# GpSimd's two column copies behind VectorE's divisions, and another order of the twelve turned chunks ahead of the exponential sums

## Chip, cores and metric

The kernel runs on the eight cores of one Trainium2 chip, each core with two of the sixteen images and no traffic between cores. The metric is the device time of the slowest core, in microseconds. Three runs of the kernel before took 454.93 to 455.51 us, with a median of 455.12 us.

## What is computed

`x` is 16 images of 56 x 56 tokens with 32 channels. Three layers follow one another, each with a residual:

```python
x = x + L0_conv_ref(_gn(x), ...)      # shifted-window attention, 7 x 7 windows, 4 heads
t = _to_tokens(x)                      # 3136 tokens of 32 channels in each image
t = t + L1_attn_ref(_ln_t(t), ...)     # token attention over all 3136 tokens
t = t + L1_ffn_ref(_ln_t(t), ...)      # 16 experts choose 8 tokens each

# L1_attn_ref
xn = x / max(norm(x), 1e-12)
sim = xn @ xn.T / 0.5
sim = softmax(sim, axis=-1) + softmax(softmax(sim, axis=-1), axis=-2)
y = x - 0.1 * sim @ x                  # then a layer norm over the channels
```

## The kernel before

**Window attention** (`window_attention`) works on 16 units, four strips by four rows of windows. For each unit TensorE makes the scores, VectorE adds a bias and takes maxima, GpSimd subtracts them (line 285), ScalarE takes the exponential, TensorE turns and attends. ScalarE copies denominators and numerators out (line 524), VectorE takes the reciprocal of the denominators and multiplies the numerators by it. That multiplication is "the division": `divide(n)` for a whole row of windows (line 707), `divide_half` (line 695) for each half of the last row. Each increments `norm_done`, and TensorE's projection waits for it (`project`, line 384; `project_half`, line 392). `add_half` (line 700) adds the projection to the residual `x_res`.

At the end of this part `x_res` is packed into `x_un` (ScalarE, lines 536, 571 and 572; VectorE, lines 755 to 757), and `tile_columns` (lines 222 to 225) copies the columns of `x_un` into `x_tile`. Two of these four copies are GpSimd's: rows that have been packed early, behind `packed` 2 and `packed` 4. The last two, of ScalarE and VectorE, come when everything is packed. TensorE then centres and turns `x_tile` (lines 451 and 455), the unit vectors `un` are made, and image 0's are split into halves of 16 bits (`parts0`). A block boundary follows, at which all engines meet.

**Token attention** (`token_attention`) begins with the unit vectors' parts turned by TensorE into the operands `left[i]` and `right[i]` (96 channels of parts by 3136 tokens). There are twelve chunks of up to eight tiles of 128 tokens (`TURNED`: image, side, chunk, PSUM bank). `turn_chunk(at)` transposes one into its bank (line 1232); the chunk at `BY_ACT` = 1 is copied out by ScalarE (line 1360), the others in order by VectorE (`chunk_out`, line 1495). Chunks 0 to 7 belong to image 0. Ahead of chunk 8, VectorE splits image 1's unit vectors (`parts1`, lines 1500 to 1503) and makes `back` (lines 1505 to 1509), for which GpSimd waits with `un` and `u_sc`. Chunks 4, 7 and 11 hold a single tile of 64 tokens.

Then come the jobs: 78 "s" jobs (39 for each image, each a group of up to 1536 columns of the similarity matrix's upper triangle, of which ScalarE takes the exponential and its sum, line 1306), and 200 "p" jobs, which make the probabilities. The s jobs use two rings of three PSUM banks, 0 to 2 and 3 to 5: TensorE can run job j only when ScalarE is done with job j - 2. TensorE also sums columns of the exponentials (`column_sums`, line 1157), which before begins behind job 6, with the sums of jobs 0 and 1. `turns_behind` says behind which job a chunk is turned. A chunk that goes to a bank used before waits until the earlier one was copied out. VectorE adds the other exponentials (line 1031). `idle_products` (line 109) are matmuls whose result nobody reads.

Of the kernel before, what the change touches and what calls it, by code (L numbers as in the profile page):

```python
# [105 lines left out]
def idle_products(pe, bank, ident16, count):  # L106

    for _ in range(count):
        pe.matmul(bank, ident16[:], ident16[:, None, :].broadcast_to([128, 4, 128]), start=True, stop=True)  # L109
# [14 lines left out]
def window_attention(nc, d, res):  # L124

    with ExitStack() as ctx:
        sb = lambda name, shape, dt=F32: ctx.enter_context(nc.sbuf_tensor(name, shape, dt))
        sem = lambda name: ctx.enter_context(nc.semaphore(name))
        t_tm, un, ident, ident16 = res["t"], res["u"], res["ident"], res["ident16"]
# [78 lines left out]
        vm_done, t_done, o_ev, rc_done, norm_done, x1_done = sem("a_vm"), sem("a_td"), sem("a_o_ev"), sem("a_rc"), sem("a_norm"), sem("a_x1")  # L208
# [11 lines left out]
        LAST = NROW - 1  # L220

        def tile_columns(eng_copy, q0, q1, done):

            src = x_un[:].rearrange("p i j -> p (i j)")[:, HT * q0:HT * q1].rearrange("p (q t) -> p t q", t=HT)
            eng_copy(x_tile[:, :, q0:q1], src).then_inc(done, 1)
# [7 lines left out]
        @block.sync  # L233
        def _(sp):
            sp.dma_start(x_cm[:], d["x"]).then_inc(ld_x, 16)

            late = ("late", "w1", "w1_b", "w2", "w2_b")
            for name in late:
                rows = d[name].rearrange("o e c -> (o e) c") if name == "w2_b" else d[name]
                sp.dma_start(res[name][:], rows).then_inc(ld_late, 16)  # L240
            sp.dma_start(centre[:], d["c_centre"]).then_inc(ld_centre, 16)
            sp.wait_ge(ld_late, 16 * len(late))

        @block.gpsimd
        def _(pool):
            for m in (w_q, w_k, w_p, w_v):
                pool.memset(m[:], 0.0).then_inc(zeroed, 1)
            pool.memset(t_tm[:, :, TILES - 1, :], 0.0).then_inc(zeroed, 1)
            pool.memset(un[:, :, TILES - 1, :], 0.0).then_inc(zeroed, 1)
            pool.memset(sq[:, HT * 4 * C:], 0.0).then_inc(zeroed, 1)  # L250
            pool.memset(eps[:], 1e-5).then_inc(zeroed, 1)

            pool.wait_ge(ld_m, 16)
            pool.wait_ge(bt_cp, 2)

            def masked(last):

                for c0, c1, v in ((0, NWIN - 1, 2 * last), (NWIN - 1, NWIN, 2 * last + 1)):
                    dims = [P2, c1 - c0, 2, P2]
                    pool.tensor_tensor(bias[:, last, c0:c1], bias_one[:, None].broadcast_to(dims),  # L260
                                       mask[:, v, None, None, :].broadcast_to(dims), ALU.add).then_inc(bias_done, 1)


            pool.wait_ge(xn_done, 2)
            masked(0)

            for b in range(STRIPS):
                v = v_mask[:, b].rearrange("p (w h) c -> p w h c", h=2)[:, :, :, C:2 * C]
                pool.tensor_copy(v, vmask.rearrange("p (h c) -> p h c", h=2)[:, None].broadcast_to([P2, NWIN, 2, C])).then_inc(heads_set, 1)

            def normed(n):
                if n >= 2:
                    pool.wait_ge(v_mm, 2 * n - 2)
                pool.wait_ge(shift_done, 1)
                src = x_cm[:].rearrange("p (w r) (x c) -> p w x r c", r=WIN, c=WIN)[:, n]
                for h2 in range(2):
                    pool.tensor_scalar(xn[n % 2][:, :, h2].rearrange("p w (r c) -> p w r c", c=WIN), src, rstd[:], shift[:],
                                       ALU.mult, ALU.add).then_inc(xn_done, 1)

            for u in range(UNITS - 1):  # L280
                if u % STRIPS == 0 and u // STRIPS < NROW - 1:
                    normed(u // STRIPS + 1)
                pool.wait_ge(max_done, u + 1)
                s = prob[:, u % 2].rearrange("p w h k -> p (w h) k")
                pool.tensor_tensor(s, s, peak[:, u % 2, :, None].broadcast_to([P2, NWIN * 2, L]), ALU.subtract).then_inc(sub_done, 1)  # L285
                if u == 4:
                    masked(1)
                if u < IMAGES:

                    pool.wait_ge(sub_done, u + 1)  # L290
                    pool.memset(left[u][K_S:K_P, :], XSCALE).then_inc(scale_set, 1)
                    pool.wait_ge(scale_set, u + 1)
            pool.wait_ge(packed, 2)
            tile_columns(pool.tensor_copy, Q_FIRST, Q_TWO, tiled_first)
            pool.wait_ge(packed, 4)
            pool.wait_ge(tiled_first, 1)
            tile_columns(pool.tensor_copy, Q_TWO, Q_THREE, tiled_first)

# [523 lines left out]
NS = len(S_GROUPS)  # L822
# [15 lines left out]
JOB = {job: j for j, job in enumerate(JOBS)}  # L838
# [74 lines left out]
def token_attention(nc, d, res):  # L913

    with ExitStack() as ctx:  # L915
        sb = lambda name, shape, dt=F32: ctx.enter_context(nc.sbuf_tensor(name, shape, dt))
        sem = lambda name: ctx.enter_context(nc.semaphore(name))
        ident, ident16 = res["ident"], res["ident16"]
# [40 lines left out]
        psum = ctx.enter_context(nc.psum_tensor("b_psum", [128, 8, BANK], F32))  # L959
# [4 lines left out]
        def bank_of(j):  # L964
# [18 lines left out]

        TURNED = [(0, 0, 0, 6), (0, 1, 0, 7), (0, 1, 1, 3), (0, 1, 2, 6), (0, 1, 3, 7), (0, 0, 1, 6), (0, 0, 2, 7), (0, 0, 3, 6),
                  (1, 0, 0, 7), (1, 0, 1, 6), (1, 0, 2, 7), (1, 0, 3, 6)]
        BY_ACT = 1
        IMAGE_1 = 8

        def wait_out(eng, at):

            if at == BY_ACT:
                eng.wait_ge(turn_act, 1)
            else:
                eng.wait_ge(turn_dve, at + 1 - (at > BY_ACT))

        def turned_chunk(at):

            i, side, k, bank = TURNED[at]  # L1000
            n0, n1 = 128 * PC[k][0], min(128 * PC[k][1], N)
# [75 lines left out]
        def _(sp):  # L1077
# [19 lines left out]

            wait_out(sp, len(TURNED) - 1)
            for a, b in ((1, 0), (0, 1), (2, 2)):
# [5 lines left out]
        def _(pe):  # L1105
# [64 lines left out]
            def own_sums_turned(i):  # L1170

                pe.wait_ge(one_done, i + 1)
                for a in range(2):
                    end = pe.matmul(own_banks[:, a], r_one[:], ident[:, 64 * a:64 * (a + 1)], start=True, stop=True)
                end.then_inc(own_mm, 1)
# [46 lines left out]
            def turn_chunk(at):  # L1222
                i, side, k, bank = TURNED[at]
                if at == IMAGE_1:
                    pe.wait_ge(parts_in, 2)
                same = [j for j in range(at) if TURNED[j][3] == bank]
                if same:
# [6 lines left out]
                end.then_inc(turn_mm, 1)  # L1234


            turns_behind = {0: (3, 4), 1: (5,), 2: (6, 7), 4: (8, 9), 5: (10, 11)}
            for at in range(3):
                turn_chunk(at)
            for at in range(3):  # L1240
                wait_out(pe, at)
            pe.wait_ge(const, 3)

            behind = [(i, s) for i in range(IMAGES) for s in range(NS)]
# [1 line left out]
            for j, (kind, n, c) in enumerate(JOBS):  # L1246
                run(j)
                for at in turns_behind.get(j, ()):
                    turn_chunk(at)
                if j == 0:  # L1250
                    wait_out(pe, 4)

                if j == 5:
                    wait_out(pe, len(TURNED) - 1)
                for i in range(IMAGES):
                    if j == i * NS + half_at:
                        running_sums(i, 0)
                    if j == (i + 1) * NS + 2:
                        running_sums(i, 1)
                        own_sums_turned(i)  # L1260
                for i, s in behind[0:2]:
                    if JOB["s", i, s] <= j - 2 and j >= (6, NS + 5)[i]:
                        column_sums(i, s)
                        behind = behind[1:]
                if kind != "p":
                    continue
                for m in wides(n, c):
                    mix_wide(m)
                    if m == TILES - 1:
                        sum_z(0)  # L1270
                for m, k in mixes(n, c):
                    mix(m, k)
# [120 lines left out]
        def _(dve):  # L1393
# [99 lines left out]
            def chunk_out(at):  # L1493
                dve.wait_ge(turn_mm, at + 1)
                dve.tensor_copy(*turned_chunk(at)).then_inc(turn_dve, 1)

            for at in range(IMAGE_1):
                if at != BY_ACT:
                    chunk_out(at)
            dve.tensor_copy(parts1[:, :, 0, :], un[:, 1]).then_inc(hi1_in, 1)  # L1500
            dve.wait_ge(hi1_in, 1)
            dve.tensor_tensor(parts1[:, :, 1, :], un[:, 1], parts1[:, :, 0, :], ALU.subtract).then_inc(parts_in, 1)
# [4 lines left out]
            whole = lambda m: m[:, 0:4 * HT].rearrange("p (t h b) -> p t h b", h=HALVES, b=IMAGES)  # L1507
            dve.tensor_tensor(back[:, :, 0:2 * HT].rearrange("p b (h t) -> p t h b", h=HALVES), whole(inv_sd), whole(longest), ALU.mult).then_inc(back_done, 1)
            dve.tensor_tensor(back[:, :, 2 * HT], inv_sd[:, 4 * HT:], longest[:, 4 * HT:], ALU.mult).then_inc(back_done, 1)
            for at in range(IMAGE_1, len(TURNED)):  # L1510
                chunk_out(at)
            dve.memset(gate_w[:], 0.0).then_inc(gate_set, 1)
            dve.wait_ge(gate_set, 1)
# [467 lines left out]
```

## Time and profile before

| | |
|---|---|
| profiled execution, device time | 454.63 us |
| its span, slowest core (core 2) | 452.8 us |
| spans of the eight cores | 450.3 to 452.8 us |
| median of three runs | 455.12 us |
| busy share on core 2: TensorE, VectorE, ScalarE, GpSimd | 89%, 76%, 73%, 13% |

Stages of core 2: window attention to 116.5 us, turned chunks and s jobs to 214 us, p jobs to about 405 us, then norms, gates and experts.

A row of a timeline has the start, the busy time of the group, engine, line and operation, output and inputs, the count (x), and in brackets how long the engine was idle just before and what released it. All times are from the span's start. "PEclk" is the granted clock of TensorE: 1.00 is 2.4 GHz, 0.50 is 1.2 GHz.

### The profile page before, as it was taken

How to read it: one execution, taken by the hardware profiler on the slowest of the kernel's cores; microseconds unless marked ns; L12 is line 12 of the kernel's file. 1: busy time of each engine (PE TensorE's matmuls, PEld its weight loads, DVE VectorE, ACT ScalarE, POOL GpSimd, SP SyncE). 2: the span in 40 equal slices, each digit the busy share in tenths (PEclk: the TensorE clock that was granted, in tenths of full speed). 3: DMA queues.
4: the chain of work that ended last, by engine and by line, in shares of the span. 5: the costliest groups of instructions: out<-in, count | busy, mean ns of one | idle time of the engine just before them, and what ended most of it. 6: DMA issues, size and time to landing. Idle time of an engine off the chain costs nothing. (4 is left out here: it accounts for less than half of the span.)

```text
span 452.8 us, 8647 instructions; the slowest of 8 cores (450.3 to 452.8 us)
## 1 busy us (share of the span) xinstructions
PE 402.0 (89%) x3512; PEld 176.9 (39%) x3512; DVE 345.7 (76%) x427; ACT 329.0 (73%) x562; POOL 58.7 (13%) x64
## 2 busy tenths in 40 slices
PE   0599999988789898889999999998999999978895
PEld 0367877865442122212323332322233333322353
DVE  2566687796567540555799999999999999999771
ACT  2319778686569999999999888886998988531441
POOL 0674643220163000000000000000000000000000
PEclk9999999999889999999999999999999999999998
DMA  7000000000010000000000000000000000000001
GB/s 186 0 0 3 1 3 0 3 1 0 4 39 16 0 1 3 2 0 3 2 2 1 4 1 0 1 1 1 2 0 1 1 2 1 1 0 0 2 2 74
DMA packets 2064, 4.17 MB, mean 9 GB/s; under 512 B 600, under 2 KB 1160, under 8 KB 2024
## 3 DMA queue, kind: packets, MB, share of 16 engines
q1 hardware_dynamic: 1480, 2.95, 2.3%
q10 hardware_dynamic: 544, 0.66, 0.5%
q8 instruction: 28, 0.46, 0.4%
q14 instruction: 12, 0.10, 0.1%
HBM read 2.13 MB, written 0.84 MB: 7 GB/s over the span
## 5 line engine op out<-in xcount | busy, mean ns | idle before, releaser
L1401 DVE SCALAR_TENSOR_TENSOR b_wid<-b_prob 128x3136 f16<-128x3136 f32 (+1 forms) x50 | 168.2, 3417 | 3.6 <-ACT b_prob L1316 3.6
L1316 ACT ACTIVATE b_prob<-b_psum 128x784 f32<-128x784 f32 (+1 forms) x200 | 152.6, 827 | 23.2 <-PE b_psum L1111 11.7
L1190 PE MATMUL b_psum<-b_prob,b_u_sc 128*32 128x384 f32 (+3 forms) x800 | 86.2, 506 | 1.8 <-ACT b_y_out L1347 1.1
L1111 PE MATMUL b_psum<-right,left 99*128 99x392 f16 (+1 forms) x400 | 85.3, 332 | 1.6 <-ACT b_prob L1316 1.3
L1306 ACT ACTIVATE b_wid<-b_psum 128x1088 f32<-128x1088 f32 (+12 forms) x72 | 73.2, 1026 | 10.4 <-PE b_psum L1120 9.8
L1111 PEld LDWEIGHTS b_psum<-right,left 99*128 99x128 f16 (+1 forms) x400 | 30.4, 98 | 81.3 <-ACT b_prob L1316 65.8
L1120 PE MATMUL b_psum<-right,left 96*128 96x512 f16 (+8 forms) x188 | 47.0, 356 | 11.5 <-ACT b_wid L1306 7.8
L1031 DVE TENSOR_TENSOR b_prob<-b_wid,b_prob 128x1344 f32<-128x1344 f32 (+12 forms) x16 | 17.6, 1119 | 25.7 <-ACT b_wid L1306 25.6
L1670 POOL MEMSET c_gate<- 96x64 f32 x1 | 0.1, 148 | 283.5 <-POOLq L915 283.5
L1120 PEld LDWEIGHTS b_psum<-right,left 96*128 96x128 f16 (+1 forms) x188 | 13.3, 99 | 51.2 <-ACT b_wid L1306 35.6
L1157 PE MATMUL b_psum<-b_wid,b_ones 128*32 128x392 f32 (+16 forms) x256 | 33.2, 429 | 0.1
L1031 DVE TENSOR_TENSOR b_e_sum<-b_wid,b_e_sum 128x1344 f32<-128x1344 f32 (+12 forms) x16 | 20.7, 1314 | 14.5 <-ACT b_wid L1306 14.3
L335 PE MATMUL a_ps_s<-a_k_heads,a_q_pair 64*98 64x196 f32 x128 | 27.7, 362 | 3.4 <-DVE a_k_heads L648 2.7
L664 DVE TENSOR_TENSOR a_prob<-a_ps_s,a_bias 98x784 f32<-98x784 f32 x16 | 15.4, 962 | 19.2 <-PE a_ps_s L335 19.0
L1190 PEld LDWEIGHTS b_psum<-b_prob,b_u_sc 128*32 128x32 f32 (+1 forms) x800 | 19.2, 108 | 26.9 <-issue 23.1
L285 POOL TENSOR_TENSOR a_prob<-a_prob,a_peak 98x784 f32<-98x784 f32 x15 | 22.5, 1502 | 35.3 <-DVE a_peak L668 35.2
L1208 PE MATMUL b_psum<-b_wid,b_z 128*32 128x416 f16 (+5 forms) x400 | 24.9, 334 | 1.4 <-ACT b_z L1340 1.2
L335 PEld LDWEIGHTS a_ps_s<-a_k_heads,a_q_pair 64*98 64x98 f32 x128 | 21.3, 176 | 8.2 <-issue 4.6
L109 PE MATMUL b_psum<-ident 128*128 128x512 f16 x75 | 19.5, 382 | 3.9 <-DVE b_y_tm L1444 1.2
L374 PE MATMUL a_ps_o<-a_prob_t,a_v_mask 98*64 98x49 f32 x512 | 18.2, 224 | 1.9 <-ACT a_prob_t L530 1.9
L552 ACT ACTIVATE a_prob<-a_prob 98x784 f32<-98x784 f32 x16 | 13.8, 860 | 8.1 <-POOL a_prob L285 8.0
L530 ACT COPY a_prob_t<-a_ps_t 98x784 f32<-98x784 f32 x16 | 13.0, 812 | 8.0 <-PE a_ps_t L355 7.7
(287 smaller groups left out, 457.7 us busy)
## 6 DMA issues: line engine op xcount, KB each, us to landing
a_x_cm<-x SPq DMA_DIRECT2D x1, 784.0 KB, 7.0
right<-left SPq DMA_DIRECT2D x3, 196.0 KB, 3.2
w_sb<-w SPq DMA_DIRECT2D x2, 256.0 KB, 7.5
out<-d_o_all SPq DMA_DIRECT2D x1, 512.0 KB, 2.9
pack<-c_pack ACTq DMA_DIRECT2D x1, 374.0 KB, 9.1
out<-d_o_all SPq DMA_DIRECT2D x1, 288.0 KB, 3.1
b_col_dram<-b_row_sb SPq DMA_DIRECT2D x14, 1.5 KB
pack<-c_pack ACTq DMA_DIRECT2D x1, 131.0 KB, 7.3
```

Of the source, the lines that this page charges most:

```text
L109: pe.matmul(bank, ident16[:], ident16[:, None, :].broadcast_to([128, 4, 128]), start=True, stop=True)
L285: pool.tensor_tensor(s, s, peak[:, u % 2, :, None].broadcast_to([P2, NWIN * 2, L]), ALU.subtract).then_inc(sub_done, 1)
L335: end = pe.matmul(ps_s[0:P2, i // 2, i % 2 * 2 * P2:(i % 2 + 1) * 2 * P2], q_pair[n % 2][s, w].rearrange("p i l -> p (i l)"), k_heads[n % ...
L1031: eng.tensor_tensor(total, new, total, ALU.add).then_inc(added, 1)
L1111: end = pe.matmul(out[:, a, :], left[i][0:rows, t * 128:t * 128 + m], right[i][0:rows, n0 + a * h:n0 + (a + 1) * h], start=True, stop=True)
L1120: end = pe.matmul(bank[0:m, a, 0:h], left[i][0:K_S, t * 128:t * 128 + m], right[i][0:K_S, c0 + a * BANK:c0 + a * BANK + h], start=True, st ...
L1157: end = pe.matmul(row_banks[q * C:(q + 1) * C, k, a:b], ones[:], slot(i, s)[:, CH * x + a - c0:CH * x + b - c0], start=t == 0 and a == 0, ...
L1190: end = pe.matmul(y_banks[q * C:(q + 1) * C, k, 0:w], u_sc[0:m, i, t, :], group_columns(prob[n % P_BUFS][0:m], q, k), start=t == 0, stop=F ...
L1208: end = pe.matmul(y_banks[q * C:(q + 1) * C, k, 0:C * len(tiles)], z16[0:m, g % Z_SETS, n - GROUPS[g][0], :], group_columns(wid[n % W_BUFS ...
L1306: act.activation(out, src, ACT.Exp, scale=2 / XSCALE ** 2, accum_out=sums[0:m, i, t, k:k + 1]).then_inc(job_out, 1)
L1316: act.activation(prob[n % P_BUFS][0:m, c * GR:(c + 1) * GR].rearrange("p (a n) -> p a n", a=2), bank_of(JOB["p", n, c])[0:m, :, 0:CH], ACT ...
L1401: dve.scalar_tensor_tensor(wid[n % W_BUFS][0:m, 0:N], p, PSCALE * C1 / C2, p, ALU.add, ALU.mult, accum_out=w_sum[0:m, n:n + 1]).then_inc(w ...
```

## The change

Three things change.

**GpSimd's two copies** wait for more: the first also for `norm_done` 3, the end of `divide(2)`, the second also for `norm_done` 5, the end of `divide_half(1)`.

**The order of the turned chunks.** Five chunks (0 to 4) are turned ahead of job 0, the seven others one behind each of jobs 1 to 7. Chunks 3 and 4 go to banks 4 and 5 in place of 6 and 7. VectorE copies out only chunks 0, 2, 3 and 4 ahead of its `parts1` and `back` work, and chunks 5 to 11 behind it. Image 0's chunks 5 to 7 thus move behind that work. The wait for the last chunk moves from job 5 to job 7, and the first column sums from job 6 to job 8.

**Idle products:** two ahead of job 0, two behind job 0. The explicit wait for chunk 0's copy is dropped, as the one for chunk 2 covers it.

```diff
             pool.wait_ge(packed, 2)
+            pool.wait_ge(norm_done, LAST)
             tile_columns(pool.tensor_copy, Q_FIRST, Q_TWO, tiled_first)
             pool.wait_ge(packed, 4)
+            pool.wait_ge(norm_done, LAST + 2)
             pool.wait_ge(tiled_first, 1)
             tile_columns(pool.tensor_copy, Q_TWO, Q_THREE, tiled_first)
...
-        TURNED = [(0, 0, 0, 6), (0, 1, 0, 7), (0, 1, 1, 3), (0, 1, 2, 6), (0, 1, 3, 7), (0, 0, 1, 6), (0, 0, 2, 7), (0, 0, 3, 6),
+        TURNED = [(0, 0, 0, 6), (0, 1, 0, 7), (0, 1, 1, 3), (0, 1, 2, 4), (0, 1, 3, 5), (0, 0, 1, 6), (0, 0, 2, 7), (0, 0, 3, 6),
                   (1, 0, 0, 7), (1, 0, 1, 6), (1, 0, 2, 7), (1, 0, 3, 6)]
...
-            turns_behind = {0: (3, 4), 1: (5,), 2: (6, 7), 4: (8, 9), 5: (10, 11)}
-            for at in range(3):
+            turns_behind = {j: (j + 4,) for j in range(1, 8)}
+            for at in range(5):
                 turn_chunk(at)
-            for at in range(3):
-                wait_out(pe, at)
+            idle_products(pe, psum[:, 0], ident16, 2)
+            wait_out(pe, BY_ACT)
+            wait_out(pe, 2)
             pe.wait_ge(const, 3)
...
                 if j == 0:
+                    idle_products(pe, psum[:, 6], ident16, 2)
                     wait_out(pe, 4)
 
-                if j == 5:
+                if j == 7:
                     wait_out(pe, len(TURNED) - 1)
...
-                    if JOB["s", i, s] <= j - 2 and j >= (6, NS + 5)[i]:
+                    if JOB["s", i, s] <= j - 2 and j >= (8, NS + 5)[i]:
...
-            for at in range(IMAGE_1):
-                if at != BY_ACT:
-                    chunk_out(at)
+            for at in (0, 2, 3, 4):
+                chunk_out(at)
...
-            for at in range(IMAGE_1, len(TURNED)):
+            for at in range(5, len(TURNED)):
                 chunk_out(at)
```

## Rows read from the trace of the kernel before

**Rows 1.** Spans and mean granted clock of the cores.

```profile
core 0: 452.7 us, clock 0.981
core 1: 451.3 us, clock 0.990
core 2: 452.8 us, clock 0.988
```

**Rows 2.** Timeline of VectorE, core 2, end of window attention.

```profile
97.46 1.85 DVE L707 TENSOR_TENSOR a_o_row<-a_o_sum,a_o_rec 128x392 f32<-128x392 f32 x1
...
101.61 0.36 DVE L695 TENSOR_TENSOR a_o_row<-a_o_sum,a_o_rec 128x196 f32<-128x196 f32 x1
...
102.49 1.37 DVE L747 RECIPROCAL a_o_rec<-a_o_den 128x196 f32<-128x196 f32 x1
103.89 0.83 DVE L695 TENSOR_TENSOR a_o_row<-a_o_sum,a_o_rec 128x196 f32<-128x196 f32 x1
```

**Rows 3.** Timeline of GpSimd, core 2: one subtraction and its two column copies.

```profile
59.17 1.50 POOL L285 TENSOR_TENSOR a_prob<-a_prob,a_peak 98x784 f32<-98x784 f32 x1 [2.94 <-DVE a_peak L668]
...
97.31 1.56 POOL L225 COPY a_x_tile<-a_x_un 128x780 f32<-128x780 f32 x1 [5.04 <-ACT a_x_un L536]
103.64 0.86 POOL L225 COPY a_x_tile<-a_x_un 128x396 f32<-128x396 f32 x1 [4.76 <-ACT a_x_un L536]
```

**Rows 4.** Timeline of VectorE, core 2: the same two operations in earlier rows of windows.

```profile
59.01 1.37 DVE L686 RECIPROCAL a_o_rec<-a_o_den 128x196 f32<-128x196 f32 x1
...
79.13 0.69 DVE L707 TENSOR_TENSOR a_o_row<-a_o_sum,a_o_rec 128x392 f32<-128x392 f32 x1
```

**Rows 5.** Timeline of TensorE, core 2: the projection behind the third division.

```profile
99.36 0.93 PE L384 MATMUL a_ps_v<-a_o_row,a_w_p 128*128 128x392 f32 x2 [0.42 <-DVE a_o_row L707]
```

**Rows 6.** Timeline of ScalarE, core 2: denominators of the last unit copied out.

```profile
101.62 0.65 ACT L524 COPY a_o_den<-a_ps_o 32x196 f32<-32x196 f32 x2 [0.53 <-PE a_ps_o L374]
```

**Rows 7.** Timeline of VectorE, core 2: first operation behind image 0's chunks, first copy-out of image 1.

```profile
125.65 0.97 DVE L1500 CAST parts<-u 128x800 f16<-128x800 f32 x1
...
128.79 0.69 DVE L1495 COPY left<-b_psum 96x1024 f16<-96x1024 f16 x1 [0.18 <-PE b_psum L1232]
```

**Rows 8.** Timeline of ScalarE, core 2: exponentials of jobs 0, 7 and 14.

```profile
120.16 1.08 ACT L1306 ACTIVATE b_wid<-b_psum 128x1088 f32<-128x1088 f32 x1 [1.10 <-PE b_psum L1120]
...
135.51 1.34 ACT L1306 ACTIVATE b_wid<-b_psum 128x1408 f32<-128x1408 f32 x1 [0.70 <-PE b_psum L1120]
...
144.64 1.15 ACT L1306 ACTIVATE b_wid<-b_psum 128x1152 f32<-128x1152 f32 x1
```

**Rows 9.** Timeline of TensorE, core 2: first turned chunks, then jobs 6 and 13.

```profile
116.95 1.51 PE L1232 MATMUL b_psum<-ident,parts 128*96 128x128 f16 x24 [0.30 <-PEq L126]
...
132.57 0.77 PE L1120 MATMUL b_psum<-right,left 96*128 96x512 f16 x3 [0.67 <-DVE left L1495]
...
142.73 0.69 PE L1120 MATMUL b_psum<-right,left 96*128 96x512 f16 x3
```

**Rows 10.** Core 1: TensorE's first turned chunks, ScalarE's job 14.

```profile
117.16 1.51 PE L1232 MATMUL b_psum<-ident,parts 128*96 128x128 f16 x24 [0.30 <-PEq L126]
...
141.74 1.15 ACT L1306 ACTIVATE b_wid<-b_psum 128x1152 f32<-128x1152 f32 x1
```

**Rows 11.** Core 0: TensorE's first turned chunks, ScalarE's job 14.

```profile
116.94 1.51 PE L1232 MATMUL b_psum<-ident,parts 128*96 128x128 f16 x24 [0.29 <-PEq L126]
...
142.81 1.15 ACT L1306 ACTIVATE b_wid<-b_psum 128x1152 f32<-128x1152 f32 x1
```

**Rows 12.** Busy times by window, core 1, the five engines, then granted clock, DMA share, GB/s.

```profile
119.00:140.00 21.00, 17.47 (x143) 7.55 (x144) 13.88 (x21) 16.62 (x26) 11.45 (x8) 1.00 0.13 31
440.00:452.00 12.00, 6.53 (x96) 4.02 (x94) 1.87 (x7) 1.07 (x2) 0.00 (x0) 0.59 0.18 70
```

**Rows 13.** The same windows of core 2.

```profile
119.00:140.00 21.00, 17.63 (x121) 9.04 (x122) 12.18 (x20) 13.61 (x22) 11.05 (x8) 0.84 0.13 31
440.00:452.00 12.00, 7.78 (x117) 5.58 (x115) 2.62 (x11) 1.27 (x3) 0.00 (x0) 0.88 0.18 70
```

## The prediction

> **What bounds the kernel now.** I read the spans of the cores first. Cores 0 and 2 end last and within 0.1 us of each other, core 1 ends 1.5 us earlier [rows 1]. A change has to help both late cores, and core 1 must not become the bound. The profiled execution took 454.63 us, 1.83 us more than core 2's span; the median of the runs is 0.49 us above it. I sum against the profiled execution and add the 0.49 at the end. A measurement can tell 0.2% (0.9 us) from no change.
>
> Next, the timelines at the two places of the change. At the end of window attention VectorE runs without a pause, and two of its divisions take far longer than their like: the whole-row division takes 1.85 us where an earlier one took 0.69, the second half's takes 0.83 where the first half's took 0.36 [rows 2, 4]. Each starts just after one of GpSimd's column copies and overlaps it: 97.46 against the copy of 97.31 to 98.87, 103.89 against 103.64 to 104.50 [rows 2, 3]. So the copies hold the divisions up.
>
> At the turned chunks, TensorE begins at 116.95, ScalarE's job 0 at 120.16, and job 14 only at 144.64 [rows 8, 9]. The eight exponentials of jobs 0 to 7 take 1.08 to 1.34 us (the widest 1.45), some 10.0 us in all, yet job 7 starts 15.35 us after job 0. ScalarE waits for TensorE there, and TensorE for VectorE's copies. From job 6 (132.57) to job 13 (142.73) TensorE never pauses: seven jobs with six of them carrying column sums in 10.16 us [rows 9]. Behind job 14, ScalarE is again nearly always busy and TensorE has time to spare, so a shift at job 14 carries on to the end.
>
> The clock differs by core. Between 119 and 140 us core 1 is granted 1.00, and core 2 0.84, that is, 2.4 GHz with stretches at 1.2 GHz [rows 12, 13]. From first turned chunk to job 14, core 1 takes 24.58 us, core 0 25.87, core 2 27.69 [rows 8 to 11]. From job 14 to the end it is the other way round: 309.56, 309.89 and 308.16 us [rows 1, 8, 10, 11], since core 1's clock is down to a mean of 0.59 in 440 to 452 us, core 2's only to 0.88 [rows 12, 13].
>
> **GpSimd's copies.** The new wait holds only GpSimd's second copy and its later memsets, which are behind the block boundary anyway. Copy 1 moves to 98.2, when the division that began at 97.46 ends after 0.69. VectorE's next operations there are copies out of PSUM and a reciprocal. A reciprocal beside GpSimd's subtraction took 1.37, exactly as one at 102.49 of which most lay beside nothing [rows 2 to 4]. So I take no cost, with an upper bound of 0.86 to 1.56 us, a whole copy, should one of them be held.
>
> The gain is not the 1.16 us of the first division. TensorE waited 0.42 for it ahead of the projection [rows 5], and behind that come the last attention and ScalarE's denominators, for which ScalarE sat idle 0.53, released by TensorE [rows 6]. So these move 0.42, to 101.20, and end at 101.85. The last reciprocal, at 102.49 only because VectorE was still late, starts at 101.90, a gain of 0.59. The second half's division then starts at 103.30 and takes 0.36: another 0.47. It ends at 103.66 instead of 104.72: **1.06 us**. Copy 2 now runs at 103.72 to 104.58, beside additions that read PSUM. VectorE's packing copies begin 1.09 after the division, at 104.75, so they are just clear of it. The rest of the block is a chain through VectorE, ScalarE and TensorE that begins with this division, so the boundary comes 1.06 earlier.
>
> The Trainium skill (SBUF — State Buffer, Who interferes with whom) says that VectorE with two SBUF inputs and GpSimd reading SBUF exclude each other for a whole instruction. The rows agree roughly: by full exclusion the first division would end at 99.56, it ended at 99.31. The sum would be the same by either, for TensorE's 0.42 ends the gain.
>
> **The chunks, full clock.** Times t are from the first turned chunk. Five chunks are 33 transposes instead of 24; at 1.51 us for 24 [rows 9] they end at 2.08. Two idle products of about 0.22 bring TensorE to 2.5; both copies that it then waits for are done by 2.3. Job 0 starts at 2.55 and its exponential at 3.27, against 3.21 before (120.16 - 116.95): 0.06 late. Then:
> - Job 1 waits for chunk 4's copy-out (3.05) and two idle products, runs at 3.5, and is ready at 4.0, while ScalarE ends job 0 at 4.38. The gap of about 1 us is gone.
> - Behind every job to 7 there is one chunk (0.5 us) and not two. A job's matmuls take 0.4 to 0.7. A pair is 1.2 us at most, an exponential 1.0 to 1.45: TensorE keeps up if the banks are free.
> - VectorE comes to chunk 5 late: its work for image 1 took 125.65 to 128.61 (the copy at 128.79 was 0.18 late for another reason), 2.98 us [rows 7]. From 3.03 it ends at 6.0, chunk 5 is out at 6.7. Chunk 7 goes to the same bank and stands in TensorE's queue ahead of job 4: job 4 runs at 6.88, its result is ready at 7.75, ScalarE is free at 7.84. It is hidden with 0.1 to spare. Later copies (each 0.69) end 0.3 or more ahead of need.
> - The transfers that SyncE sends behind the last chunk start earlier; job 39 needs them, far behind.
>
> So ScalarE runs jobs 0 to 7 without a pause and ends job 6 at 3.27 + 8.7 = 11.97 (job 7 at 13.3). TensorE can start job 8 at 12.02. From there, the deferred column sums come in the same order, on six jobs in a row (8 to 13), where before one of the seven between 6 and 13 had none. That is 10.16 less one plain job (about 0.73): 9.43. Job 14 starts on TensorE at 21.45, and on ScalarE 0.75 later, at **22.2**. Here the new bound shows: jobs 8 to 13 are TensorE's, and ScalarE waits some 0.3 us in each; about 2 us of the 7 that smooth chunks bring are given back. Chunk 8's old wait for image 1's parts is gone, as these are ready at 5.5.
>
> **Sum.** Job 14 by core, then its own rest as before: core 0, 116.94 - 1.06 + 22.2 = 138.08, and 309.9: 447.97. Core 1, 117.16 - 1.06 + 22.2 = 138.3, and 309.56: 447.86. Core 2, 138.09; but with core 1's kind of tail (309.6 to 309.9), since the cores without long low stretches at the chunks are those whose clock falls early at the end: 447.7 to 448.0. The slowest takes 448.0, 4.8 less than 452.8. Device time 449.8, and with 0.49 for the median **450.3 us**.
>
> **Rivals.**
> 1. *The clock still falls at the chunks.* For it: TensorE pauses 0.6 us at t = 6.2 and waits again ahead of job 8. Against it: the first pauses of about 1 us, behind which it fell before, are filled. Price by the rows above: 1.3 us (core 0 against core 1) to 3.1 us (core 2 against core 1): 451.6 to 453.4. One late core of eight is enough. 0.22.
> 2. *GpSimd's copies do nothing for the time*: the divisions are slow for another reason, or the moved copies hold the operations behind. The chunks' part stays: 451.4. 0.09. By the rule of the Trainium skill (same section), a plain VectorE copy within SBUF may also need the shared ports; then the packing copies behind the second division could be held.
> 3. *The end's clock stays up longer on all late cores* and the tail is core 2's: 1.4 less, 448.9. 0.09.
> 4. *Slower:* the clock falls late, at t = 10 to 12, and stays low across jobs 8 to 14, where TensorE is the bound. At half clock a low stretch costs half its length. The gain of 4.8 is used up by one of 9.6 us, and 11.4 us make it 0.9 slower, 456. Against it: TensorE has no pause there. 0.03.
>
> The forecast's own case has 0.55; the rest (0.02) is spread. The range must reach rival 3 and its margin below (448.3), and most of rival 1 above (452.8). Faster by over 0.2%: forecast, rivals 2 and 3, nearly all of 1, 0.94; within 0.2%: the end of rival 1, 0.03; slower, 0.03.
>
> **What would show it.** Divisions of 0.7 and 0.36 us, GpSimd's copies at 98.2 and 103.7, the first turned chunk near 115.9. ScalarE's jobs 0 to 7 back to back within 10.1 us; TensorE's job 4 behind a wait for chunk 5's copy of some 0.6 us; ScalarE waiting about 0.3 us in each of jobs 9 to 14; job 14 22.2 us behind the first chunk; granted clock 1.00 from 115 to 140 us; a tail of 309.6 to 309.9 us. I am wrong if job 4 holds ScalarE up, if the clock falls, or if the column sums take longer in a row than they did apart.

## The result and the profile after

The changed kernel took 448.53 us in the median, the kernel before 455.02 us. The ratio is 0.9856, with a 95% interval of 0.9844 to 0.9868. That is 6.5 us less, where 4.8 less was forecast (450.3 us). The time lies in the range (448.3 to 452.8 us) but close to its lower end: the size of the gain was taken too small. In three executions below (467.9, 471.8 and 493.1 us) one die, that is four cores, ran long at a lower granted clock than the other; they are left out of medians and ratios. The profiled execution took 448.95 us, 5.7 less than that of before; its slowest core is core 1:

```profile
core 0: 445.4 us, clock 0.996
core 1: 447.1 us, clock 0.988
core 2: 445.8 us, clock 0.996
```

**VectorE at the end of window attention**, core 1, timeline, answering to [rows 2]:

```profile
96.67 0.57 DVE L710 TENSOR_TENSOR a_o_row<-a_o_sum,a_o_rec 128x392 f32<-128x392 f32 x1
...
98.14 1.38 DVE L745 RECIPROCAL a_o_rec<-a_o_den 128x196 f32<-128x196 f32 x1
99.55 0.36 DVE L698 TENSOR_TENSOR a_o_row<-a_o_sum,a_o_rec 128x196 f32<-128x196 f32 x1
...
101.02 1.38 DVE L750 RECIPROCAL a_o_rec<-a_o_den 128x196 f32<-128x196 f32 x1 [0.51 <-ACT a_o_den L527]
102.44 0.36 DVE L698 TENSOR_TENSOR a_o_row<-a_o_sum,a_o_rec 128x196 f32<-128x196 f32 x1
...
103.89 0.20 DVE L758 COPY a_x_un<-a_x_res 64x75 f32<-64x75 f32 x1
```

GpSimd on the same core, answering to [rows 3]:

```profile
97.37 1.57 POOL L225 COPY a_x_tile<-a_x_un 128x780 f32<-128x780 f32 x1 [5.89 <-DVE a_o_row L710]
102.92 0.88 POOL L225 COPY a_x_tile<-a_x_un 128x396 f32<-128x396 f32 x1 [3.98 <-DVE a_o_row L698]
```

The divisions take 0.57 and 0.36 us (1.85 and 0.83 before). The reciprocal beside the first copy keeps its 1.38, and the second copy is over at 103.80, just ahead of the packing copies at 103.89. The last reciprocal now waits for ScalarE's denominators, 0.51 us. From the last maximum (93.37, line 671) to the first turned chunk (115.04) it is 21.67 us, on core 2 before 22.80.

**TensorE from the first chunk to the column sums**, core 1, answering to [rows 9]:

```profile
115.04 2.12 PE L1235 MATMUL b_psum<-ident,parts 128*96 128x128 f16 x33 [0.30 <-PEq L126]
...
117.53 0.63 PE L1123 MATMUL b_psum<-right,left 96*128 96x512 f16 x3
...
121.50 0.23 PE L1235 MATMUL b_psum<-ident,parts 64*96 64x64 f16 x1 [0.20 <-DVE left L1500]
121.66 0.80 PE L1123 MATMUL b_psum<-right,left 96*128 96x512 f16 x3
...
125.70 0.77 PE L1123 MATMUL b_psum<-right,left 96*128 96x512 f16 x3 [0.16 <-ACT b_wid L1311]
126.40 0.23 PE L1235 MATMUL b_psum<-ident,parts 64*96 64x64 f16 x1
127.11 0.73 PE L1123 MATMUL b_psum<-right,left 96*128 96x512 f16 x3 [0.49 <-ACT b_wid L1311]
127.77 1.50 PE L1160 MATMUL b_psum<-b_wid,b_ones 128*32 128x392 f32 x14
129.21 0.74 PE L1123 MATMUL b_psum<-right,left 96*128 96x512 f16 x3
...
136.38 1.30 PE L1123 MATMUL b_psum<-right,left 96*128 96x512 f16 x6
```

ScalarE beside it (jobs 0, 7, 8, 9, 14), answering to [rows 8, 10]:

```profile
118.25 1.08 ACT L1311 ACTIVATE b_wid<-b_psum 128x1088 f32<-128x1088 f32 x1 [1.10 <-PE b_psum L1123]
...
126.84 1.36 ACT L1311 ACTIVATE b_wid<-b_psum 128x1408 f32<-128x1408 f32 x1
128.16 1.32 ACT L1311 ACTIVATE b_wid<-b_psum 128x1344 f32<-128x1344 f32 x1
129.99 1.29 ACT L1311 ACTIVATE b_wid<-b_psum 128x1344 f32<-128x1344 f32 x1 [0.42 <-PE b_psum L1123]
...
137.08 1.13 ACT L1311 ACTIVATE b_wid<-b_psum 128x1152 f32<-128x1152 f32 x1
```

Jobs 0 to 8 start without a pause. TensorE now waits for ScalarE at jobs 7 and 8, and from job 8 it is TensorE that sets the pace: job 8 at 127.11 to job 14 at 136.38. Job 14 comes 22.04 us behind the first chunk. The granted clock of core 1, in windows, answering to [rows 12]:

```profile
113.00:122.00 9.00, 8.38 (x72) 4.90 (x72) 7.58 (x17) 6.08 (x12) 2.43 (x9) 1.00 0.02 5
122.00:140.00 18.00, 17.17 (x134) 6.23 (x132) 12.60 (x14) 17.09 (x27) 11.10 (x8) 1.00 0.14 34
...
432.00:436.00 4.00, 4.00 (x47) 3.41 (x46) 0.86 (x4) 0.20 (x1) 0.00 (x0) 1.00 0.00 0
436.00:440.00 4.00, 3.91 (x37) 1.98 (x34) 1.05 (x5) 0.00 (x0) 0.00 (x0) 0.57 0.02 4
440.00:444.00 4.00, 2.50 (x40) 1.56 (x40) 0.81 (x2) 1.07 (x2) 0.00 (x0) 0.50 0.00 0
```

Core 2 in the last two of these windows:

```profile
436.00:440.00 4.00, 3.81 (x68) 2.35 (x66) 1.05 (x5) 0.00 (x0) 0.00 (x0) 1.00 0.02 4
440.00:444.00 4.00, 1.10 (x28) 0.74 (x28) 0.81 (x2) 1.07 (x2) 0.00 (x0) 0.80 0.31 122
```

Cut at the same three marks (last maximum, first turned chunk, job 14's exponential), the cores compare so:

| stage, us | before | after |
|---|---|---|
| last maximum to first chunk | 22.8; 24.36 on core 0 | 21.6 to 21.7 |
| first chunk to job 14 | 24.6 (cores 1, 3, 4), 25.9 (0), 27.6 to 27.7 (2, 5, 6, 7) | 22.03 or 22.04 on all eight |
| job 14 to the first p job | 69.9 | 69.7 |
| job 14 to the end | 308.0 to 308.2 (2, 5, 6, 7), 309.5 to 309.9 (0, 1, 3, 4) | 307.8 to 307.9 on seven, 310.0 on core 1 |

The spans of the two slowest cores, 2 before and 1 after, differ by 5.7 us. Of these, 0.78 are no gain of the change: core 1's last maximum after lies 0.78 earlier than core 2's before, as a core's start varies from core to core. 1.13 come from the first stage, 5.65 from the second, and 1.86 are lost at the end, since core 2 before had the short end and core 1 after has the long one.

### The profile page after: what moved, and what is told of

Read it like the earlier page. It is cut to its first block and busy times, and to the rows that moved or that the text cites. A ratio compares the mean times of both kernels' runs of the same rounds, so it can differ in the third digit from the quotient of the medians.

```text
span 447.1 us, 8655 instructions; the slowest of 8 cores (443.1 to 447.1 us)
## 1 busy us (share of the span) xinstructions
PE 400.6 (90%) x3516; PEld 175.4 (39%) x3516; DVE 343.0 (77%) x427; ACT 329.1 (74%) x562; POOL 59.5 (13%) x64
## 5 line engine op out<-in xcount | busy, mean ns | idle before, releaser
L1123 PE MATMUL b_psum<-right,left 96*128 96x512 f16 (+8 forms) x188 | 45.8, 347 | 9.1 <-ACT b_wid L1311 7.5
L338 PE MATMUL a_ps_s<-a_k_heads,a_q_pair 64*98 64x196 f32 x128 | 27.7, 362 | 3.4 <-DVE a_k_heads L651 2.7
L109 PE MATMUL b_psum<-ident 128*128 128x512 f16 x79 | 20.7, 382 | 3.9 <-DVE b_y_tm L1449 1.2
L377 PEld LDWEIGHTS a_ps_o<-a_prob_t,a_v_mask 98*64 98x64 f32 x512 | 16.2, 138 | 6.3 <-ACT a_prob_t L533 5.3
(287 smaller groups left out, 450.3 us busy)
```

The costliest lines, as they stand in the source:

```text
L338: end = pe.matmul(ps_s[0:P2, i // 2, i % 2 * 2 * P2:(i % 2 + 1) * 2 * P2], q_pair[n % 2][s, w].rearrange("p i l -> p (i l)"), k_heads[n % ...
L377: end = pe.matmul(ps_o[image * 2 * C:(image + 1) * 2 * C, i * L:(i + 1) * L], v_mask[:, 2 * pair + image, 2 * (half * NWIN // 2 + i) + hp, :],
L1123: end = pe.matmul(bank[0:m, a, 0:h], left[i][0:K_S, t * 128:t * 128 + m], right[i][0:K_S, c0 + a * BANK:c0 + a * BANK + h], start=True, st ...
```

## The experiments

On cores whose clock does not fall from 2.4 to 1.2 GHz in them, the first two stages repeat to 0.06 us from core to core and from profile to profile, so each kernel below is read by them first. "Total" is the median of the runs of that kernel, with its ratio to the kernel before on the same chip.

**1. GpSimd's waits alone.** The kernel before, with the two waits.

```diff
             pool.wait_ge(packed, 2)
+            pool.wait_ge(norm_done, LAST)
...
             pool.wait_ge(packed, 4)
+            pool.wait_ge(norm_done, LAST + 2)
```

> The kernel before with GpSimd's two new waits alone. Theory (the copies held the two divisions up): from the last maximum to the first turned chunk 21.6 us on every core instead of 22.8; divisions of 0.57 and 0.36 us; the stage from first turned chunk to job 14 stays at 24.6 to 27.7 us by the core's clock; in all about 1.2 us less than before, ratio 0.9975. Rival (the divisions are slow for another reason, or the moved copies hold their new neighbours): 22.8 us, ratio 1.000.

Last maximum to first chunk: 21.62 to 21.65 us on all cores. To job 14: 24.58 on seven cores, 27.88 on core 4, which had two stretches at the lower clock. Total 452.6 us, ratio 0.9949 (0.9935 to 0.9962). The mechanism holds, the rival falls. VectorE on core 1:

```profile
96.83 0.57 DVE L709 TENSOR_TENSOR a_o_row<-a_o_sum,a_o_rec 128x392 f32<-128x392 f32 x1
...
102.58 0.36 DVE L697 TENSOR_TENSOR a_o_row<-a_o_sum,a_o_rec 128x196 f32<-128x196 f32 x1
```

The total fell by 2.3 us, 1.1 more than the stage explains. In the profiles, the clock fell at the chunks on one core here and on five before, and the end's clock fell early on one core here and on four before; what decides either is not shown (experiment 8).

**2. The chunks alone.** The changed kernel without the two waits.

```diff
-            pool.wait_ge(norm_done, LAST)
...
-            pool.wait_ge(norm_done, LAST + 2)
```

> The changed kernel without GpSimd's two waits. Theory: the new order of the chunks is worth what is left, 22.0 us from first turned chunk to job 14 on every core, with the window part back at 22.8 us; about 5.2 us less than before in all, ratio 0.9885. Rival (the parts need each other, the clock stays up only because the window part's pauses are shorter too): stretches at a lower clock return at the chunks on some cores, 24 us or more to job 14 there, and at least 1 us less of gain.

First chunk to job 14: 22.03 or 22.04 on all cores, the clock at 1.00. So the parts do not need each other there. The first stage is back at 22.8 on five cores, and 24.3 to 24.4 on cores 1, 4 and 7. Core 4's TensorE shows why, in windows and the timeline:

```profile
97.50:101.00 3.50, 3.50 (x33) 2.12 (x33) 2.99 (x5) 1.69 (x2) 0.00 (x0) 0.51 0.00 0
```

```profile
94.58 1.14 PE L375 MATMUL a_ps_o<-a_prob_t,a_v_mask 98*64 98x49 f32 x32 [0.59 <-ACT a_prob_t L531]
96.18 0.88 PE L356 MATMUL a_ps_t<-pack,a_prob 98*98 98x98 f32 x8 [0.46 <-ACT a_prob L553]
97.48 1.67 PE L385 MATMUL a_ps_v<-a_o_row,a_w_p 128*128 128x392 f32 x2 [0.42 <-DVE a_o_row L708]
```

TensorE pauses 0.59, 0.46 and 0.42 us in a row; behind the third, its clock is 1.2 GHz, and the projection takes 1.67 instead of 0.93. The third pause is the one for the slow division. In the kernels without the waits this fall came on 4 of 24 cores (core 0 before, three here), in the eleven profiles with at least the first wait (88 cores), on none. Total 450.8 us, ratio 0.9905 (0.9890 to 0.9920): 4.1 us less than before and not the 5.2 expected. Beside the three falls here, seven of eight cores had the long end (309.3 to 310.3 us). A gain of the rival's size is missing, but not at the chunks, where the rival puts it.

**3. The first wait alone.**

```diff
             pool.wait_ge(packed, 4)
-            pool.wait_ge(norm_done, LAST + 2)
```

> The changed kernel without GpSimd's second wait, with the first one kept. By the working of the prediction, the first wait brings the part by which the last unit comes earlier, the second only keeps the second copy off the last division: GpSimd's second copy starts when the packing of the row before is done, near 102.4 on a core whose last division starts at 102.4, so that division takes 0.9 to 1.3 us instead of 0.36 and the stage from last maximum to first turned chunk takes 22.2 to 22.6 us (21.6 with both waits, 22.8 with none). Rival (the second wait is worth nothing): 21.6 us.

22.25 to 22.28 us from last maximum to first chunk: 0.53 come from the first wait, 0.64 from the second. The one run took 450.39 us. VectorE and GpSimd on core 1:

```profile
102.66 1.01 DVE L697 TENSOR_TENSOR a_o_row<-a_o_sum,a_o_rec 128x196 f32<-128x196 f32 x1
```

```profile
102.58 0.86 POOL L225 COPY a_x_tile<-a_x_un 128x396 f32<-128x396 f32 x1 [3.39 <-ACT a_x_un L538]
```

The copy began 0.08 us ahead of the division and held it to 103.67, 0.23 behind its own end at 103.44. That is 0.65 more than the division's own 0.36, and the stage lost the same. The copy waits for the packing of the row before, which has moved forward with the division, and so it still hits it.

**4. No idle products.** The changed kernel without the four.

```diff
-            idle_products(pe, psum[:, 0], ident16, 2)
...
-                    idle_products(pe, psum[:, 6], ident16, 2)
```

> The changed kernel without the four idle products ahead of and behind job 0. Theory A (the order itself gains, the clock follows from fewer pauses): TensorE pauses about 0.45 us twice, the clock stays at 1.00 between 113 and 140 us, job 14 comes 21.9 to 22.1 us behind the first chunk, time as the changed kernel within 0.2%. Theory B (the idle products keep the clock up): on some cores the clock is down to 0.50 for some 4 us at the chunks, and job 14 comes 1.3 to 3 us later there, ratio to before about 0.990 instead of 0.986.

Job 14 comes 21.88 us behind the first chunk on all cores, 0.15 sooner than with them: job 0's exponential starts at 3.06 and not at 3.21. TensorE pauses where the idle products were, but for 0.22 and 0.24 us and not 0.45. Core 2:

```profile
118.38 1.26 PE L1123 MATMUL b_psum<-right,left 96*128 96x512 f16 x5 [0.22 <-ACT right L1363]
...
120.32 0.60 PE L1123 MATMUL b_psum<-right,left 96*128 96x512 f16 x2 [0.24 <-ACT b_wid L1309]
```

```profile
119.00:140.00 21.00, 19.58 (x153) 8.04 (x156) 16.16 (x20) 19.98 (x31) 11.92 (x8) 1.00 0.12 30
```

No core's clock fell at the chunks. Total 447.9 us, ratio 0.9842 (0.9829 to 0.9856). Theory A holds: with this order the clock stays up without the idle products.

**5. The old order with idle products in its pauses.**

```diff
+            idle_products(pe, psum[:, 0], ident16, 3)
             for at in range(3):
                 wait_out(pe, at)
...
+                if j == 4:
+                    wait_out(pe, 6)
+                    idle_products(pe, psum[:, 7], ident16, 5)
                 for at in turns_behind.get(j, ()):
                     turn_chunk(at)
                 if j == 0:
+                    idle_products(pe, psum[:, 4], ident16, 2)
```

> The kernel before, old order, with idle products in TensorE's three pauses (three ahead of job 0, two behind chunks 3 and 4, five ahead of chunk 8). If the clock alone made the difference between cores: every core takes the 24.6 us of the undisturbed cores from first turned chunk to job 14 (they were 24.6 to 27.7), time 1 to 3 us less than before, ratio 0.994 to 0.998. If order gains the rest: 24.6 and not 22.0. If it is all clock: near 22.0. If pauses do not matter for the clock: 27.7 on some cores still, ratio 1.000.

24.58 us to job 14 on all eight cores, and no fall there. Core 2, answering to [rows 13]:

```profile
119.00:140.00 21.00, 19.53 (x152) 8.13 (x151) 14.13 (x21) 17.08 (x27) 11.43 (x8) 1.00 0.12 31
```

So of the 5.65 us that the slowest core gained, 3.1 were the clock's, and 2.54 the order's at an unchanged clock. That the idle products are what kept the clock up here is likely but rests on one profile: in experiment 1 it fell on only one of eight cores without them. Total 452.77 us, ratio 0.9943 (0.9928 to 0.9959).

**6. Image 0's chunks copied out first.**

```diff
-            for at in (0, 2, 3, 4):
+            for at in (0, 2, 3, 4, 5, 6, 7):
                 chunk_out(at)
...
-            for at in range(5, len(TURNED)):
+            for at in range(8, len(TURNED)):
```

> The changed kernel with VectorE copying out image 0's chunks 5 to 7 ahead of its work for image 1, and chunks 8 to 11 behind it. Theory (image 1's parts have to be ready early, the delay of chunk 5's copy is hidden): chunk 5's copy comes early, but VectorE then waits for chunk 7 (turned near t = 6.4 us), ends image 1's parts near 8.9, and TensorE stands ahead of chunk 8 for some 1.5 us; job 14 comes 23 to 24 us behind the first chunk instead of 22.03, the time 1 to 2 us longer. Rival (where image 1's work lies makes no difference within this order): 22.0 us.

23.14 us on five cores, 24.38 to 24.45 on three. Total 452.44 us, ratio 0.9939 (0.9918 to 0.9959). TensorE on core 2:

```profile
124.68 0.98 PE L1235 MATMUL b_psum<-ident,parts 128*96 128x128 f16 x8 [1.66 <-DVE parts L1507]
125.45 1.43 PE L1123 MATMUL b_psum<-right,left 96*128 96x512 f16 x3
```

Its granted clock before and behind the pause:

```profile
119.00:124.50 5.50, 3.99 (x29) 1.96 (x27) 3.61 (x6) 5.50 (x9) 0.00 (x0) 1.00 0.00 1
124.50:128.50 4.00, 3.82 (x23) 2.56 (x24) 2.14 (x6) 1.99 (x4) 2.95 (x2) 0.57 0.00 0
```

TensorE stands for image 1's parts, 1.66 us, as the theory said; that alone costs 1.1, and where the clock falls behind the pause another 1.3. VectorE's order is thus a large part of the change: its work for image 1 has to be done while the chunks of image 0 wait.

**7. Sums from job 7.** Chunks 10 and 11 both behind job 6.

```diff
-            turns_behind = {j: (j + 4,) for j in range(1, 8)}
+            turns_behind = {1: (5,), 2: (6,), 3: (7,), 4: (8,), 5: (9,), 6: (10, 11)}
...
-                if j == 7:
+                if j == 6:
                     wait_out(pe, len(TURNED) - 1)
...
-                    if JOB["s", i, s] <= j - 2 and j >= (8, NS + 5)[i]:
+                    if JOB["s", i, s] <= j - 2 and j >= (7, NS + 5)[i]:
```

> The changed kernel with the last two chunks (10 and 11) both behind job 6 and the column sums from job 7 on instead of job 8. Theory (behind job 7 TensorE's total work is the bound, and the start of the sums does not matter): job 14 starts on ScalarE 21.9 to 22.2 us behind the first chunk, as in the changed kernel (22.03). Rival (the late start of the sums costs what jobs 9 to 14 lose, some 0.3 us each): 0.7 us or more earlier, 21.3 us or less.

22.63 us on all cores, 0.6 later: neither theory's number. TensorE on core 2:

```profile
127.16 0.77 PE L1123 MATMUL b_psum<-right,left 96*128 96x512 f16 x3 [0.72 <-DVE left L1500]
127.85 1.50 PE L1160 MATMUL b_psum<-b_wid,b_ones 128*32 128x392 f32 x14
```

Two chunks behind one job bring back the wait for VectorE's last copies, 0.72 us. The rival's gain is not there; that the start of the sums does not matter is not shown either, as the edit changed both. Total 450.3 us, ratio 0.9885 (0.9869 to 0.9902), more than 0.6 us worse: in the profile every core had the early fall at the end (309.5 to 310.5 us from job 14).

**8. The end.** At the end, TensorE's clock falls in every profile, but some 5 us sooner on some cores than on others (436.5 us on core 1 after, 442 on core 2). I call these the early and the late fall. Job 14 to the end takes 307.7 to 308.2 us with the late fall, 309.2 to 310.5 with the early one. I tried idle products in the experts' pauses, and moving the end by more of them ahead of the last mixes (all from the kernel of experiment 4):

```diff
                 ... .then_inc(lanes_mm, 1)
+            idle_products(pe, banks[3][:], ident16, 1)
...
             end.then_inc(h_mm, 1)
+            idle_products(pe, banks[3][:], ident16, 1)
```

> The kernel without the four idle products (no_idle), plus one idle product in each of two pauses of the experts, behind the products with same_row and behind h_mm. In no_idle, job 14 to the end took 307.8 us on six cores and 309.4 to 309.7 on the two whose clock fell near 435 to 437 us. Theory (the early fall comes from the many tiny matmuls there, and a few wide ones prevent it): all cores near 308.0 to 308.3 us, the median 0.5 to 1 us less than no_idle. Rival (the fall comes by where the stage lies in time): one to three cores still at 309.5 or more, all cores 0.2 to 0.4 us longer, median not better than no_idle.

Three cores had the early fall all the same (310.1 to 310.3 us), the others took 308.2 to 308.3, that is 0.45 longer. Total 449.54 us, ratio 0.9868 (0.9851 to 0.9884). The rival holds: these idle products only cost.

```diff
-            idle_products(pe, psum[:, 0], ident16, 6)
+            idle_products(pe, psum[:, 0], ident16, 12)
```

> The kernel no_idle with six more idle products (about 1.3 us) ahead of the last mixes, so that the end is the same work, 1.3 us later. Theory (whether the clock falls early at the end hangs on where that stretch lies in time): job 14 to the end is 307.8 + 1.3 = 309.1 us on a core without the early fall and 310.7 or more with it, and the share of cores with it changes from two in eight to most. Rival (it is chance for each core, or hangs on the activity alone): still about two in eight.

> The same with twelve more idle products (about 2.6 us). Theory: 310.4 us without the early fall, 312.0 or more with it; by the position in time the share of cores with the early fall differs again from that of six products. Rival: the same share as with none and with six.

The second kernel has 18 in place of 12. Six more moved nothing (307.7 to 307.9 us still on the cores with the late fall, so they fit into a pause), and three of eight cores had the early fall; so this was a repeat of experiment 4. Twelve more moved the end by 0.87 (to 308.7 us), with four of eight. The one run of each took 448.39 and 450.34 us. As a test of position in time this decides nothing.

What does speak to it is a count over the profiles, for cores whose clock didn't fall between the last maximum and job 14, by the length of that stretch:

| last maximum to job 14, us | kernels | cores with the early fall |
|---|---|---|
| 43.5 | experiments 4 and 9 without idle products, six more at the end | 10 of 24 |
| 43.65 | the changed kernel, twice | 3 of 16 |
| 44.3 | experiments 3 and 7 | 15 of 16 |
| 44.8 | experiments 2 and 6 | 9 of 10 |
| 46.2 | experiment 1 | 1 of 7 |
| 47.4 | before and experiment 5 | 9 of 11 |

The 3 of 16 is a low draw. The runs that were not profiled have each core's mean granted clock, and in the five profiles of the first two rows it tells the falls apart: 0.981 or 0.988 to 0.990 with the early fall, 0.984 to 0.985 or 0.995 and more with the late one. By it, over all eight runs of the changed kernel the early fall came on 30 of 64 cores, over the eight of the version without idle products on 25 of 64, and over three of experiment 7 on 19 of 24. Experiment 3 has its one run (7 of 8). It differs from the changed kernel by 0.64 us ahead of the chunks and by nothing at the end; against 30 of 64 that is a hint, not a proof.

A core's own start says more. In the same five profiles none of the 18 cores whose last maximum lay behind 93.37 us had the early fall, and 13 of the 22 others had it. So where the end lies in time does play a part; by what rule stays open.

**9. The changed kernel and experiment 4 again**, on one chip.

> The changed kernel once more, beside the version without the four idle products on the same chip. From first turned chunk to job 14 22.03 us on every core, from last maximum to first chunk 21.6 us, time 448.0 to 449.0 us; the number of cores whose clock falls before 440 us may differ from the one in eight of the first profile.

> The version without the four idle products once more. If they cost their 0.15 us and keep nothing up: 21.88 us to job 14 on every core, the clock at 1.00 there, and the time equal to or up to 0.3 us less than the changed kernel's on this chip. If the clock needs them now and then: a core with a low stretch at the chunks and a median above that of the changed kernel.

The changed kernel: 22.03 us to job 14, 21.6 us for the first stage, early falls at the end on two cores of the profile, 448.58 us, ratio 0.9861 (0.9845 to 0.9878). Without the idle products: 21.88 us, no low stretch at the chunks, early falls at the end on five cores of the profile, 448.18 us, ratio 0.9849 (0.9834 to 0.9863). The 0.15 us is sure in the stage; in the total the two aren't told apart, though the version without is ahead both times. Nothing found here is faster than it.

## Why the prediction was right, and where not

- **The copies hold the divisions up**: shown by experiments 1 to 3. I had 1.06 us for it, it is 1.18. The mis-sized step is the pause of 0.42 ahead of the projection: the projection now begins 0.72 us behind the start of the last turn (98.01 against 97.29), where it was 1.30 before (99.36 against 98.06), so 0.58 are gained there. By the trace the projection now starts 0.16 ahead of the turn's end at 98.17, and so the pause was not all that the late input cost. TensorE on core 1 after, then on core 2 before:

```profile
97.29 0.88 PE L358 MATMUL a_ps_t<-pack,a_prob 98*98 98x98 f32 x8 [0.47 <-ACT a_prob L555]
98.01 0.85 PE L387 MATMUL a_ps_v<-a_o_row,a_w_p 128*128 128x392 f32 x2
```

```profile
98.06 0.88 PE L355 MATMUL a_ps_t<-pack,a_prob 98*98 98x98 f32 x8 [0.47 <-ACT a_prob L552]
```

  The 0.47 of the second division is right (0.83 to 0.36). The second wait is worth 0.64 in experiment 3 because the copy began 0.08 ahead of the division there and 0.25 ahead of it before, and so held it longer.
- **Core 0's fall in window attention**: the sum kept it for core 0, whose first chunk it put at 116.94 - 1.06. Behind the waits no core had it (21.60 us to the first chunk where core 0 before took 24.36), so core 0 gained 2.76 us there and not 1.06. The forecast didn't hang on it, as core 1 came to 447.86 beside core 0's 447.97.
- **No cost for the moved copies**: right, the reciprocal takes 1.38 and the packing copies 0.20 and 0.17. The Trainium skill (SBUF — State Buffer, Who interferes with whom) has the loser block fully; by that the division of experiment 3 would end at 103.44 + 0.36 = 103.80, it ended at 103.67. The trace agrees roughly.
- **Jobs 0 to 7 without a pause, job 4 just hidden behind chunk 5's copy**: right. TensorE stood 0.20 for that copy, not 0.6, as VectorE began on image 1 at t = 2.85 and not 3.03, and its small operations overlap. Job 8 at t = 12.07 (12.02 forecast).
- **TensorE bound from job 8 to 14**: right, 9.27 us for 9.43, the one step of the second stage that was 0.16 too large. Job 14 at 22.04, forecast 22.2.
- **Clock at the chunks**: rival 1 didn't occur. In the ten profiles with image 1's work ahead of chunk 5's copy, none of 80 cores fell there; with the old order it was 5 of 8 before and 1 of 8 in experiment 1, and with the new order in experiment 6, where that work comes later, 3 of 8.
- **The rest "as before"**: job 14 to the first p job is 0.24 shorter on every core. Experiment 2 has that too and experiments 1 and 5 have not, so it comes with the new order; by what is open.
- **The end**: this step failed. I gave the early fall to all cores, because before it came exactly on those without two falls at the chunks. In the profiled run it came on one of eight, over the four runs on 14 of 32. The length of the tail itself was near: 309.6 to 309.9 us forecast, 310.05 on core 1 and 309.88 on core 5 of experiment 9. And the core that ended last had the early fall in all eight runs of the changed kernel, by its mean clock of 0.988 to 0.990. What did not occur is the pair that the sum was made of, a late start with an early fall: it has the first chunk at 115.9 to 116.1 us, and those two cores have it at 115.04 and 114.68. The cores that started later had the short tail of 307.8 us, as rival 3 says for the late cores.
- **The size of the gain**: 6.5 us by the medians, 4.8 forecast. Of the 1.7 between them, 0.12, 0.16 and 0.24 are the steps above, and some 1.2 remain. The start of the slowest core, 0.8 to 1.4 us earlier than in the sum, is the likeliest source; the runs without a profile don't show it. The measured 448.5 us lies nearer to rival 3's 448.9 than to the forecast's 450.3 and only 0.2 above the lower bound, so that it lies in the range is in part the width of the range.

## What to carry to other kernels

Where engines hand a short chain to each other, compare each operation with its own like elsewhere in the trace. One that takes 1.85 us instead of 0.57 beside another engine's copy points to a gain that no busy share tells of, and a wait that put the slack engine's work behind it cost nothing here. In a start-up of many small hand-overs, it paid to spread one small piece behind each job and to let the copying engine do the next input's work early; the idle products could then go. Cut every core's span at fixed marks before explaining a total: 2 us of clock at the end can hide or double what an edit does. And count such falls over all runs, as one profile of eight cores had 1 where the next run had 4.

## What the runs showed of the hardware

- The clock at the end falls early or late on the same work, at a cost of 1.4 to 2.8 us. On core 1 after, from 432 to 436 us, TensorE is busy throughout by the records (4.00 of 4.00), with many small matmuls, and the fall comes right behind it. Over eight runs of one kernel it fell early on 30 of 64 cores. In five profiles of it and of the version without idle products it never did on the 18 cores that started last.
- Three pauses of 0.4 to 0.6 us with short work between them were followed by the lower clock on 4 of 24 cores; with the last of them gone, on none of 88.
- A single pause of 1.66 us at the chunks was followed by it on three of eight cores.
- VectorE's reciprocal (1.38 us) and its copies out of PSUM (0.37 and 0.36 us) keep their time beside GpSimd's copy; its product of two tensors in SBUF does not (1.85 us for 0.57, 1.01 for 0.36).
